# The low parts of four projections: from VectorE to a second ScalarE copy and a GpSimd subtraction

### What does this kernel compute?

```python
q = (x @ wq.T + bq).reshape(B, T, H, D)      # H = 16, D = 16
k = (x @ wk.T + bk).reshape(B, T, KV, D)     # KV = 4
v = (x @ wv.T + bv).reshape(B, T, KV, D)
...                                          # rotary embedding
scores = jnp.einsum('btkgd,bskd->bkgts', qg, k) * scale
scores = scores + mask[None, None, None]
p = jax.nn.softmax(scores, axis=-1)
out = jnp.einsum('bkgts,bskd->btkgd', p, v).reshape(B, T, C)
return out @ wo.T + bo
```

### What does the change do?

For pieces 2 to 5 ScalarE, after the high part, copies the bank with the bias once more as f32 (`whole`), into the last of the three buffers of `pt`, which the loop first writes at its step 2. GpSimd subtracts the high part from that copy and writes the low part (`rest`). VectorE's four calls of `low` go. Piece 5's matmul waits for the f32 copy of piece 2 instead of its low part. GpSimd's four subtractions stand two ahead of the parts of row maxima 0 and two behind them.

```diff
+    def whole(self, act, i, rows):
+        _, _, bias = self.bufs(i)
+        act.activation(rows, self.bank(i), ACT.Identity, bias=bias).then_inc(self.part_whole, 1)
+
+    def rest(self, pool, i, rows):
+        hi, lo, _ = self.bufs(i)
+        pool.wait_ge(self.part_whole, i - 1)
+        pool.wait_ge(self.part_high, i + 1)
+        pool.tensor_tensor(lo, rows, hi, ALU.subtract).then_inc(self.part_low, 1)
...
+    def whole_rows(i):
+        return PT[0:KVD if project.ORDER[i][1] == KD else P, PT_BUF - 1, i - 2, :]
...
             if a == 20:
-                pe.wait_ge(part_low, 3)
+                pe.wait_ge(project.part_whole, 1)
                 project.part(pe, 5, 0)
...
         project.high(act, 2)
+        project.whole(act, 2, whole_rows(2))
         for d in range(KD):
             norm.high(act, 1, d)
         project.high(act, 3)
+        project.whole(act, 3, whole_rows(3))
         copy_stack(3)
         project.high(act, 4)
+        project.whole(act, 4, whole_rows(4))
         project.high(act, 5)
+        project.whole(act, 5, whole_rows(5))
...
-            if a == 5:
-                project.low(dve, 2)
-            if a == 11:
-                project.low(dve, 3)
-            if a == 19:
-                project.low(dve, 4)
-            if a == 24:
-                project.low(dve, 5)
...
+        project.rest(pool, 2, whole_rows(2))
+        project.rest(pool, 3, whole_rows(3))
         parts(0)
+        project.rest(pool, 4, whole_rows(4))
+        project.rest(pool, 5, whole_rows(5))
         parts(1)
```

More of the change, by code:

```diff
@@ L1220, in __init__ @@
         self.part_low = k.sem("part_low")
+        self.part_whole = k.sem("part_whole")
         self.ready = k.sem("projection_ready")
```

### What did one profiled run look like?

The page is one execution under the profiler, slowest core; times in us unless marked ns, Lnnn a source line. Parts: engine busy times, 40 slices in busy tenths (PEclk is TensorE's granted clock), DMA queues, the critical chain, the costliest instruction groups (busy, mean ns, idle before and its releaser), DMA issues. The chain is left out here.

```text
span 591.8 us, 10270 instructions; the slowest of 8 cores (582.0 to 591.8 us)
## 1 busy us (share of the span) xinstructions
PE 516.5 (87%) x3814; PEld 253.3 (43%) x3814; DVE 438.3 (74%) x937; ACT 345.3 (58%) x502; POOL 183.7 (31%) x217
## 2 busy tenths in 40 slices
PE   0789999878989899999999998969969879999956
PEld 0445655423312223332334354635554545846434
DVE  3757789667798999999996459788876774673244
ACT  0627874412547787788787873833335646775724
POOL 1010101300027786576647400290003444100004
PEclk9989999978559999999999999989998999998979
DMA  8780000022220000000000000000007000000000
GB/s 214 222 256 3 1 0 2 1 51 72 91 62 2 1 2 2 1 2 3 3 1 1 1 2 1 2 0 2 0 1 230 2 1 0 1 2 1 3 0 18
DMA packets 16256, 18.63 MB, mean 31 GB/s; under 512 B 7960, under 2 KB 13752, under 8 KB 15952
## 3 DMA queue, kind: packets, MB, share of 16 engines
q1 hardware_dynamic: 14672, 17.26, 10.1%
q10 hardware_dynamic: 1536, 0.73, 0.5%
HBM read 16.34 MB, written 1.57 MB: 30 GB/s over the span
## 5 line engine op out<-in xcount | busy, mean ns | idle before, releaser
L1641 DVE TENSOR_REDUCE maxima<-banks 128x1 f32<-128x512 f32 x256 | 159.5, 682 | 15.6 <-PE banks L1474 14.7
L1613 ACT ACTIVATE pt<-banks 128x1024 f32<-128x1024 f32 x128 | 129.1, 1025 | 37.3 <-PE banks L1496 33.3
L1474 PE MATMUL banks<-k_stack,q_stack 48*128 48x512 f16 x256 | 87.5, 423 | 1.9 <-DVE maxima L1641 1.1
L1511 PE MATMUL banks<-pt,v_aug 128*32 128x256 f32 x1024 | 80.4, 394 | 0.1
L1496 PE MATMUL banks<-q_stack,k_stack 58*128 58x512 f16 x256 | 70.4, 396 | 0.0
L1474 PEld LDWEIGHTS banks<-k_stack,q_stack 48*128 48x128 f16 x256 | 20.8, 95 | 68.4 <-DVE maxima L1641 41.2
L1692 POOL TENSOR_TENSOR pt<-pt,own 128x512 f32<-128x512 f32 x32 | 40.6, 1278 | 20.1 <-ACT pt L1613 20.1
L641 PE MATMUL banks<-x_high,w 128*128 128x512 f16 x104 | 41.9, 403 | 2.5 <-DVE moe_s L737 2.5
L641 PE MATMUL banks<-x_low,w 128*128 128x512 f16 x104 | 41.8, 402 | 0.0
L1958 PE MATMUL banks<-x_high,w 128*128 128x512 f16 x104 | 40.3, 387 | 1.2 <-DVE w_gate_up L2049 1.2
L943 PE MATMUL banks<-x_high,wq_ternary 128*128 128x512 f16 (+1 forms) x96 | 35.0, 374 | 6.5 <-PEq L94 3.7
(11 more groups left out here) (384 smaller groups left out, 1010.2 us busy)
## 6 DMA issues: line engine op xcount, KB each, us to landing
w<-in_w SPq DMA_DIRECT2D x3, 832.0 KB, 10.4
w_gate_up<-in_w_gate_up SPq DMA_DIRECT2D x1, 2048.0 KB, 10.7
v_aug<-in_zeros SPq DMA_DIRECT2D x4, 512.0 KB
q_stack<-qk_parts SPq DMA_DIRECT2D x18, 64.0 KB, 2.4
w_proj<-in_w_proj SPq DMA_DIRECT2D x1, 1024.0 KB, 10.4
q_stack<-in_zeros SPq DMA_DIRECT2D x2, 512.0 KB
k_stack<-qk_parts SPq DMA_DIRECT2D x12, 48.0 KB, 2.0
x<-in_x ACTq DMA_DIRECT2D x1, 512.0 KB, 7.8
```

Source lines behind the costliest of these rows:

```text
L1474: pe.matmul(PS[:, bank["max", a], :], QS[rows, pair, half * CH + i * P:half * CH + (i + 1) * P], KS[rows, pair // 2, kh * CH:(kh + 1) * CH ...
L1511: mm = pe.matmul(PO[32 * g:32 * g + 32, cols], VA[:, ev % NKV, key_tile(r), :], PT[:, r % PT_BUF, g, cols], start=(st == 0 and piece == 0) ...
L1613: act.activation(PT[:, r % PT_BUF, 2 * j:2 * j + 2, :], PS[:, 2 * j:2 * j + 2, :], ACT.Exp).then_inc(exp_done, 1)
L1641: dve.tensor_reduce(M[:, p, e * TPC + i:e * TPC + i + 1, kh], PS[:, bank["max", a], :], X_AX, ALU.max).then_inc(max_done, 1)
```

### How long did it take before?

| | before |
|---|---|
| time, median of 3 | 590.89 us (589.54 to 653.45) |
| time of the profiled execution | 593.9 us |
| its span (slowest core; all cores 582.0 to 591.8) | 591.8 us |
| PE busy | 516.5 us (87%) |
| DVE busy | 438.3 us (74%) |
| ACT busy | 345.3 us (58%) |
| POOL busy | 183.7 us (31%) |
| maxima on VectorE, 256 tiles | 159.5 us, 682 ns each |

### What did the forecast say?

From 145 us TensorE was taken as the limit, with VectorE nearly full too from 157. Minus 0.6 us for the last subtraction and plus 0.3 for the key stack gave minus 0.3: 590.6 us, 8 in 10 between 587.0 and 594.0.

### Did it help?

Run time stayed within half a per cent, up by 0.46%.

The changed kernel takes 592.87 us, the median of 8 runs (591.89 to 594.01), against 590.58 us before: the ratio of the two is 1.0046, with a 95% interval of 1.0032 to 1.0059. In some runs one die ran at a lower clock, as in the one of 653.91 us before; all ratios here and the medians of the experiments are taken without such runs, while the 590.58 us are the median of all eight (590.2 us without them). The changed kernel is slower by 2.3 to 2.7 us, small but clear of the measurement's uncertainty.

The account below looks back on a forecast made before the run.

Parts of the forecast that it names:

- a shift of the clock near 146 us: Ahead of the loop, TensorE's clock might fall at another time, around 146 us, moving the time some us either way.
- VectorE's last subtraction, minus 0.6 us: At 156.28 us, before three maxima: without it, the chain to TensorE's next row transpose starts up to 0.66 us sooner; minus 0.6.
- The key stack, plus 0.3 us: TensorE's last stack of key parts, released at 144.18 us: ScalarE's second copy and GpSimd's subtraction end about 144.4; plus 0.3 us.
- The local sum of minus 0.3 us: Ahead of the main loop: minus 0.6 us and plus 0.3 us together give minus 0.3 us, no change.
- The two other subtractions: In the score tiles ahead of the loop: they feed only stores needed much later; no time was counted for them.
- the rival: GpSimd needs 3 us per half-precision subtraction, not 1.28; loop's first score 5 us later, about 595 us; no separate chance.

### Why was the prediction wrong?

The prediction was 590.6 us and no change; the kernel became slower, by a ratio of 1.0046 (1.0032 to 1.0059). The measured 592.87 us lie inside the range of 587.0 to 594.0, but 0.3 us less was forecast and 2.3 to 2.7 us more came.

**The main cause.** In the attention loop TensorE stands still for 1.9 us, about 28 us after its first score, because GpSimd is late with the parts of one set of row maxima. Before the change the pause begins 15.8 to 16.6 us after the granted clock has come back from 0.50, and the clock stays at 1.00 behind it on all eight cores. After the change it begins at 15.5 or at 16.7 to 17.0 us on five cores of eight, and on those the clock falls to 0.50 for 3.4 to 6.8 us: the loop takes 172.8 to 174.9 us there and 171.4 to 172.1 on the three others. Two experiments show it from both sides. With GpSimd's late operations moved and the pause thus cut to 0.3 us, the changed kernel takes 588.57 us and the old one 589.20, no difference that can be measured. And 0.6 us of idle VectorE work put into the old kernel ahead of the pause (one more maximum, read by nobody) cost 3.3 us, with such a fall on five cores of eight. The falls were counted in one execution of each kernel. Over 8 runs against 15, a core of the changed kernel spends 63.0 us at half clock against 60.3 and has a span of 587.7 us against 586.5.

The Trainium skill, "TensorE: Matmul & The Clock Gate", section "What's actually happening", says that the window in which the chip judges recent activity runs free and doesn't start anew with a kernel. The traces fit this: in one execution of the old kernel the clock's first return in this layer came 7.4 to 10.3 us after TensorE's first stack, depending on the core. The same pause, at 193.7 us of the span on core 3 of both kernels, was followed by a fall in one and not in the other. By the same section the clock has two levels, 1.2 and 2.4 GHz; the records of all six traces show 0.5 and 1.0 alone.

**The step that failed** is the sum's silent assumption that the 172 us of the loop stay as they are. The loop took 1.5 us more in the mean of eight cores and 2.5 to 3 us more on four of them. The prediction named a shift of the clock near 146 us, "either way", and gave it no time and no chance of its own. Such a shift came too, behind the key stack (below), but it left the first score where it was in the mean. The one that cost the time was behind the pause near 196 us, whose wait stands in the trace of before as 1.88 to 1.92 us on every core and wasn't looked at.

**VectorE's last subtraction, minus 0.6 us**: it was said that a chain of maxima and a row transpose behind it would start sooner. It did, where the clock's record is alike in both kernels (core 1 before, core 6 after): from the key stack to that transpose it took 11.7 us before and 10.8 after. On the other cores a clock fall at another place outweighs it, and the time is 10.3 to 13.6 us before and 10.8 to 12.2 after.

**The key stack, plus 0.3 us**: it was said that ScalarE's second copy and GpSimd's subtraction reach TensorE later than VectorE's one operation. TensorE's wait grew from 1.68 to 1.90 us, by 0.22. GpSimd took 1.14 us, less than the 1.28 assumed. But the wait was priced as a delay alone. Where it began 6.6 to 6.7 us after the clock's return, 1.68 us left the clock up (two cores of the old kernel) and 1.90 us was followed by 3.4 us at half clock (two cores of the changed one), and the first score came 0.7 us later. With this piece given back to VectorE the kernel took 591.50 us, a ratio of 1.0013 (0.999 to 1.0037), which can't be told from the old kernel. Six cores then still had a fall behind the later pause, of 3.4 us, where the changed kernel had 6.8 on four of its five. So this piece may carry much of the loss, by way of the clock, and how much stays open. Its delay by itself doesn't show: without the later pause the two kernels are equal although the changed one still has this wait of 1.90 us.

**The local sum of minus 0.3 us** fits what the traces show ahead of the loop in the mean, and that is partly luck. From TensorE's first stack to its first score it is 41.0 us over the 24 cores of three kernels with the old pieces (the old one and the two with an edit behind that stretch) and 40.7 us over 16 cores of two with the new ones. Single cores range from 38.8 to 44.0 us, and the change brings 0.8 us less on cores with one record of the clock and 0.7 us more on cores with another. Such moves take the distance between the clock's return and the pause from 16.0 to 15.5 us on the first and from 16.2 to 16.6 or 16.7 on the second.

**The two other subtractions, and the rival**: it was said that they feed only stores which are needed much later. TensorE's first score waited for nothing in either kernel, so this held, though the queue's first load of row maxima, behind these stores, was issued 1.1 us later on the pair of cores with the same record of the clock (31.2 and 32.3 us after the first stack). The rival was 3 us for each GpSimd subtraction and a late first score. It didn't occur: they took 1.15 us. That ScalarE is mostly idle here was read too kindly, as it is busy 6.33 of the 12 us from 157 us on; nothing shows that this cost time.

### What carries over to other kernels?

Ahead of a small change, list the longer pauses of TensorE between stretches of full clock (here those of 1.7 to 1.9 us), also those far behind the edit, and how long after the clock's return each begins; where one is followed by a fall on some cores and not on others, the cost of a small shift can be the fall's, several times the shift. Remove such a pause before small moves are judged: here that made the two kernels equal and both faster than the old one (0.9962 and 0.9971 of it). Compare the same stage on all cores, and two single cores only where the clock's record is alike; the slowest core's pages alone would have shown a span that got shorter, 591.8 to 590.4 us, while the median time got longer.

### What did the runs show of the hardware?

- A pause of TensorE of 1.9 us was enough for the clock to fall, and the fall mostly came late: in core 3 it began 1.9 us after TensorE had resumed at full clock, and held for 6.8 us of full work. On 15 of the 16 cores with such a fall it began 1.2 to 1.9 us after TensorE had resumed, on one 0.4 us before. Over the 32 cores of four kernels that have this pause (the old one, the changed one, the old one with the extra maximum, and the changed one with the key piece back on VectorE) it began 15.8 to 16.6 us after the clock's return on 16, and none had a fall behind it; on the other 16 it began at 15.5 or from 16.7 to 17.4 us, and all had one.
- A difference of 0.22 us in a wait can decide as well. Over all six traces, on the cores where TensorE's wait for the key stack began 6.6 to 6.75 us after the clock's return, a wait of 1.68 us had no fall behind it on five of five, and one of 1.90 us a fall of 3.4 us on six of six. At 6.8 us the wait of 1.68 us had a fall on two of two.
- GpSimd took 1.15 us for 128 x 512 with a half-precision operand and result, against 1.28 us for its multiplication of 128 x 512 in f32, and 1.14 us for 64 partitions: half the partitions saved nothing. ScalarE's copy was alike, 0.67 us for 64 partitions and 0.68 for 128.
